# Blocks of four experts, sums left in PSUM, and another order of loads in the two FFNs of a three-layer kernel

## The chip, the cores and the metric

The kernel runs on all 8 cores of one Trainium2 chip. Each core takes half of the tokens of one of four sequences; there is no traffic between cores. The metric is device microseconds of the slowest core. PE is TensorE, DVE VectorE, ACT ScalarE, POOL GpSimd, SP the engine that here only issues DMAs.

## The reference, cut to what matters

```python
x = x + 0.5 * ffn(layernorm(x))      # first FFN: 1024 tokens on each core
x = x + attention(layernorm(x))      # 16 heads, causal, 2 null keys per head
x = x + 0.5 * ffn(layernorm(x))      # second FFN: 512 tokens on each core

def ffn(x):   # DM=128, 32 experts (e), 4 sets (s), expert size 32 (f); t: the 32 tokens of a group n
    logits = einsum('bntd,des->bntes', grouped, Wc) + bc + tie
    perm = (logits == max(logits, over t))            # each (e, s) picks one token of each group
    permuted = einsum('bntd,bntes->bnesd', grouped, perm)
    inner = relu(einsum('bnesd,esdf->bnesf', permuted, W1) + b1)
    result = einsum('bnesf,esdf->bnesd', inner, W2) + b2
    return einsum('bnesd,bntes->bntd', result, perm)
```

The null keys of attention are normalised too: the sum of their squares is needed once, for the 32 of them.

## The kernel before

`build` calls `ffn` (names `f1_`), `attention` and `ffn` again (`f2_`). Each is one block: every engine ends its part before the next begins. `ffn` is written once; `opening` is set in the first and `closing` in the second. A core has 8 tiles of 128 tokens in the first FFN (NG = 32 groups of 32 tokens) and 4 in the second (NG = 16). Each engine runs its own list of instructions in order; semaphores tie them.

An FFN in order: statistics (DVE, POOL), normalising (DVE, ACT), transposes and logits (PE, L234 and L239), the maximum and `permT` (DVE, L506 to L512), its transposes (`chosen`, L246; copied by ACT, `keep_perm`, L416), the gathering of tokens into `G` (`gather`, L255; copied by ACT and DVE, `keep_tokens`, L352), and then the two layers:

- F(j), `first(j)`, L270: the first layer of block j, which is INNER = 8 experts. 32 products, each with a 128x32 weight into one quarter of the partitions, 32 columns wide; the trace has two records for each fp32 product, so 64. The sums go to bank `H_BANKS[j]` of PSUM.
- A(j), L527: DVE adds the bias b1 and writes the result to `raw` in SBUF.
- The relu of the four sets, from `raw` into `hb`: three by ACT (L432), one by DVE (L531); in block 2 of the first FFN all four by ACT (`by_act`). Each takes 32 partitions by INNER*NG elements.
- S(j), `second(j)`, L287: the second layer, always OUTER = 4 experts, so two to a block: 4 products of 128x128 by 128 columns, 8 records. It waits for the relus of its block.
- K(j), `keep_results`, L367 (the last in the first FFN in two halves, L364): DVE adds b2 and writes `R`.

PE's order is F0 F1 fill S0 S1 F2 S2 S3 F3 S4 S5 S6 S7. DVE's is A0 A1 K0 K1 A2 K2 K3 A3 K4 to K7, with its relu behind each A. `keep_clock` (L84) are filler products of 128 columns, whose results nobody reads. Behind the layers come transposes of `R` (`turned`, L321), copies (L372), the scattering back (`give`, L328) and the addition to x (L544).

Loads are issued by SP in one queue. At the start: x in two halves, `choice`, `small`, `nk` (all three on `small_loaded`, and all waited for before the logits), W1 (2048 KB), b1, W2 (2048 KB), b2. After F1: the first part of `w_all`, 768 KB (L1413). After S0: its second part, 960 KB, and three loads of 512 KB for attention (L1416 to L1419). `w_all` is split into `wh` (ACT, `copy_high`, L1494: the first part behind block 2's relus, the second behind block 3's) and `wl` (POOL, L1455). POOL also zeroes `hb` (L1433, L1444, and `hb2` for the second FFN at the very end, L1456) and takes the inverse roots of the null keys' norms (L54 to L63), whose squares DVE sums (`square_null_keys`, L1461 to L1468) before A(0).

Of the kernel before, what the change touches and what calls it, by code (L numbers as in the profile page):

```python
# [86 lines left out]
def ffn(nc, x, tiles, ident, tie, weights, loaded, pre, hb, zeroed=None, opening=None, bn=None, bn_next=None, closing=None):  # L87
# [13 lines left out]
    INNER = 8  # L101
# [16 lines left out]
    by_act = lambda j: NS if opening and j == 2 else NS - 1  # L118
    with ExitStack() as ctx:  # L119
# [19 lines left out]
        raw = sb("raw", [P, NE, NG])  # L139
# [38 lines left out]
        h_bank = lambda j: ps[H_BANKS[j]][:, 0:INNER * TWICE * NG].rearrange("p (e n) -> p e n", e=INNER)  # L178
# [5 lines left out]
        if opening:  # L184
            @block.sync
            def _(sp):
                opening["sync"](sp)
                sp.wait_ge(h_full, 2)
                opening["sync_between"](sp)
                sp.wait_ge(r_full, 1)  # L190
                opening["sync_later"](sp)
# [24 lines left out]
        def _(pe):  # L216
# [14 lines left out]
            for q in range(PARTS):  # L231
                pe.wait_ge(z_ready[q], 1 if measured else 2)
                for t in range(SIZE):
                    ins = nc.tensor.transpose(ps[Z_BANKS[q]][:, P * t:P * t + P], z[:, SIZE * q + t, :], ident[:, :])  # L234
                ins.then_inc(zT_full, 1)
                if loaded and q == 0:
                    pe.wait_ge(loaded[0], 3 * 16)
                pe.wait_ge(zT_ready, q + 1)
                nc.tensor.matmul(ps[LOGIT_BANKS[q]][:, 0:SIZE * P], wc[:, :], zT[:, columns(q)], start=True, stop=True).then_inc(logits, 1)  # L239
            keep_clock(nc, ident, ps[7][:, 0:P], 2)  # L240
# [19 lines left out]
            keep_clock(nc, ident, ps[7][:, 0:P], 3)  # L260
# [45 lines left out]
            second_of(0)  # L306
            first(2)
            second_of(1)
            first(3)
            second_of(2)  # L310
            second_of(3)
# [63 lines left out]
        def _(act):  # L375
# [27 lines left out]
            else:  # L403
# [7 lines left out]
                turned_tokens(1)  # L411

# [13 lines left out]
            for j in range(INNER_STEPS):  # L426
# [3 lines left out]
                for s in range(by_act(j)):  # L430
                    rows = slice(F * s, F * s + F)
                    ins = nc.scalar.activation(hb[rows, mine, s, :], raw[rows, mine, :], ACT.Relu)  # L432
                ins.then_inc(h_by["act"], 1)
                if opening and j == 2:
                    opening["scalar_between"](act)
# [6 lines left out]
        def _(dve):  # L442
# [59 lines left out]
            if loaded:  # L502
                dve.wait_ge(loaded[0], 3 * 16)
# [12 lines left out]
            if opening:  # L516
                opening["vector_later"](dve)
# [5 lines left out]
            for j in range(INNER_STEPS):  # L523
# [3 lines left out]
                nc.vector.tensor_tensor(raw[:, mine, :], h_bank(j)[:, :, 0:NG], b1[:, mine].unsqueeze(2).to_broadcast([P, INNER, NG]), ALU.add).then_inc(raw_ready, 1)  # L527
                dve.wait_ge(raw_ready, j + 1)
                for s in range(by_act(j), NS):
                    rows = slice(F * s, F * s + F)  # L530
                    ins = nc.vector.tensor_scalar(hb[rows, mine, s, :], raw[rows, mine, :], 0.0, None, ALU.max)  # L531
# [800 lines left out]
def build(nc, d, out):  # L1332
# [9 lines left out]
    with ExitStack() as ctx:  # L1342
# [59 lines left out]
        def load(sp):  # L1402
# [4 lines left out]
            sp.dma_start(small[:, :], d["small"]).then_inc(small_loaded, 16)  # L1407
            sp.dma_start(nk[:, :, :], d["null_kv"].rearrange("h c d -> (h c) d").unsqueeze(1).to_broadcast([ROWS, 2, DH])).then_inc(small_loaded, 16)
            for to, name, loaded in ((w1, "W1", first_loaded), (b1, "b1", first_loaded), (w2, "W2", second_loaded), (b2, "b2", second_loaded)):
                sp.dma_start(to[:], d[name]).then_inc(loaded, 16)  # L1410

        def load_weights(sp):
            sp.dma_start(w_all[:, 0:HALF, :, :], d["w_qkv"][:, 0:HALF, :, :]).then_inc(qkv_loaded, 16)  # L1413

        def load_later(sp):
            sp.dma_start(w_all[:, HALF:, :, :], d["w_qkv"][:, HALF:, :, :]).then_inc(qkv_later_loaded, 16)  # L1416
# [18 lines left out]
        def make_attention_constants(pool):  # L1435
# [20 lines left out]
            nc.gpsimd.memset(hb2[:, :, :, :], 0.0)  # L1456

        def square_null_keys(dve):
            dve.wait_ge(small_loaded, 3 * 16)
            dve.wait_ge(ident_made, 1)  # L1460
            nc.vector.tensor_tensor(nsq[:, :], nk[:, 0, :], nk[:, 0, :], ALU.mult).then_inc(null_reduced, 1)  # L1461
            nc.vector.scalar_tensor_tensor(scales[:, :], qs_col[:, :], 8.0, ks_col[:, :], ALU.mult, ALU.mult)
            nc.vector.scalar_tensor_tensor(row_scales[:, :], qs[:, :], 8.0, ks[:, :], ALU.mult, ALU.mult)

            dve.wait_ge(null_reduced, 1)
            nc.vector.tensor_reduce(ns[:, :], nsq[:, :], AX.X, ALU.add).then_inc(null_reduced, 1)
            dve.wait_ge(null_reduced, 2)
            nc.vector.tensor_scalar(ns[:, :], ns[:, :], 1e-24, None, ALU.max).then_inc(null_squared, 1)  # L1468
# [27 lines left out]
        def first_high(act):  # L1496
            act.wait_ge(qkv_loaded, 16)
# [4 lines left out]
            "scalar_between": first_high,  # L1502
# [5 lines left out]
            "tokens": tokens,  # L1508
            "sync_between": load_weights,
            "sync_later": load_later,  # L1510
            "scalar": first_table,
            "vector_later": square_null_keys,
# [81 lines left out]
```

## Time and profile before

| | |
|---|---|
| median of 3 runs | 249.66 us (249.43 to 249.74) |
| the profiled execution itself | 250.04 us |
| span of its slowest core, number 6 | 248.3 us (all cores: 245.6 to 248.3) |
| busy, of the span | PE 93%, DVE 74%, ACT 63%, POOL 42% |
| first FFN, core 6 | 0 to 44.4 us |
| attention, core 6 | 44.4 to 220.6 us |
| second FFN, core 6 | 220.6 to 246 us, then the last store |
| landing after issue, core 6 | small 3.7 us, nk 4.3 (issued at 2.84), w_all 5.2 (768 KB), the three 512 KB loads 8.9 to 11.3 |
| ACT copies w_all into wh, core 6 | first part 1.47 us, second part 1.79 us from 34.29 |
| ACT copies the first turned tile, core 6 | at 36.74 |
| POOL, core 6 | zeroes half of hb, 1.81 us, 16.23 to 18.03; 13 steps of the inverse root 4.6 us; wl 3.45 and 4.30 us, the last ends at 40.46; leaves at 42.2 |
| DVE's five instructions on the null keys, core 6 | 19.59 to 20.31 |

Times are microseconds from the start of the core's span. A line of the timeline shows the start, the busy time, engine, source line, operation, what it writes and reads with shapes, the number of instructions merged (x), and in brackets how long the engine had been idle and what released it. "issue" there is a wait for nothing that the profile shows.

### The profile page before, as it was taken

What the parts mean: (1) busy time and instruction counts of PE and PEld (TensorE: products, weight loads), DVE (VectorE), ACT (ScalarE), POOL (GpSimd) and SP (SyncE); (2) the same over time, 40 slices, a digit from 0 to 9 for tenths busy, and PEclk for the clock granted to TensorE, in tenths of its full rate; (3) what the DMA queues carried; (4) which work ended last, traced back from release to release, by engine and by line L of the source; (5) the groups of instructions that cost most, each with busy time, mean ns of one, the idle gap of its engine ahead of it and who ended that gap; (6) DMA issues with size and microseconds to landing.
All of it is one profiled execution on the core that took longest, in us unless ns stands there. A gap on an engine that the chain in (4) does not pass through costs nothing. (4 is left out here: it accounts for less than half of the span.)

```text
span 248.3 us, 7313 instructions; the slowest of 8 cores (245.6 to 248.3 us)
## 1 busy us (share of the span) xinstructions
PE 230.9 (93%) x2777; PEld 202.0 (81%) x2777; DVE 184.0 (74%) x501; ACT 157.7 (63%) x409; POOL 104.2 (42%) x270
## 2 busy tenths in 40 slices
PE   6785999897988999999999999999999999977995
PEld 2475988797968979989988989988978888766894
DVE  3574468477688699989879799788989799265443
ACT  2544482655639959948949948948948858343421
POOL 7583177503568474672338138559046001010000
PEclk9999799889799999999999999999999999999999
DMA  7892790000000000000000000000000000000001
GB/s 151 263 301 90 243 293 12 1 3 0 0 0 3 4 1 3 1 3 0 3 4 0 0 4 0 4 4 0 3 0 3 0 3 4 3 1 1 5 3 42
DMA packets 3363, 9.04 MB, mean 36 GB/s; under 512 B 512, under 2 KB 2432, under 8 KB 3072
## 3 DMA queue, kind: packets, MB, share of 16 engines
q1 hardware_dynamic: 3328, 8.58, 11.6%
q8 instruction: 22, 0.36, 0.6%
q14 instruction: 13, 0.11, 0.2%
HBM read 8.31 MB, written 0.26 MB: 35 GB/s over the span
## 5 line engine op out<-in xcount | busy, mean ns | idle before, releaser
L1089 ACT ACTIVATE a_prob<-a_prob,a_neg_max 128x1024 f32<-128x1024 f32 (+3 forms) x64 | 53.3, 838 | 25.3 <-DVE a_neg_max L1211 25.2
L1211 DVE CUSTOM_DVE_ANT_0 a_prob<-a_ring,dist,a_null_min 128x512 f32<-128x512 f32 (+1 forms) x64 | 44.7, 740 | 8.0 <-PE a_ring L939 7.5
L947 PE MATMUL a_ring<-ident,a_prob 128*128 128x128 f32 x320 | 42.9, 275 | 0.7 <-ACT a_vectors L1110 0.7
L965 PE MATMUL a_outT<-a_probT,a_v 128*64 128x128 f32 x640 | 38.9, 275 | 0.0
L947 PEld LDWEIGHTS a_ring<-ident,a_prob 128*128 128x128 f32 x320 | 35.5, 140 | 3.7 <-issue 2.6
L965 PEld LDWEIGHTS a_outT<-a_probT,a_v 128*64 128x64 f32 x640 | 34.6, 137 | 4.2 <-issue 3.2
L1082 ACT COPY a_probT<-a_ring 128x512 f32<-128x512 f32 (+1 forms) x56 | 27.7, 558 | 4.1 <-PE a_ring L947 3.9
L824 POOL TENSOR_TENSOR a_unit<-a_vectors,a_rnorm 128x512 f32<-128x512 f32 x22 | 22.5, 1044 | 13.5 <-DVEq L1264 12.5
L854 POOL TENSOR_TENSOR a_square<-a_vectors 128x512 f32<-128x512 f32 x21 | 22.4, 1082 | 10.2 <-DVE a_probT L1197 4.7
L996 PE MATMUL a_ring<-wh,a_xh 128*128 128x256 f32 (+2 forms) x72 | 24.7, 344 | 0.0
L1197 DVE COPY a_probT<-a_ring 128x512 f32<-128x512 f32 (+1 forms) x40 | 22.2, 577 | 3.3 <-PE a_ring L947 3.2
L997 PE MATMUL a_ring<-wl,a_xh 128*128 128x256 f32 (+2 forms) x72 | 22.1, 307 | 0.0
L998 PE MATMUL a_ring<-wh,a_xl 128*128 128x256 f32 (+2 forms) x72 | 22.1, 306 | 0.0
L1211 DVE CUSTOM_DVE_ANT_0 a_prob<-a_ring,dist,a_half_min 128x512 f32<-128x512 f32 (+1 forms) x32 | 20.8, 674 | 1.3 <-PE a_ring L939 0.9
L935 PE MATMUL a_ring<-a_kh,a_qh 64*128 64x512 f32 (+1 forms) x96 | 19.9, 409 | 0.7 <-DVE a_neg_max L1211 0.5
L287 PE MATMUL f_ps<-hb,w 128*128 128x128 f32 x128 | 17.7, 298 | 0.4 <-ACT hb L432 0.4
L939 PE MATMUL a_ring<-a_kh,a_ql 64*128 64x512 f32 (+1 forms) x96 | 17.2, 351 | 0.0
L937 PE MATMUL a_ring<-a_kl,a_qh 64*128 64x512 f32 (+1 forms) x96 | 17.2, 352 | 0.0
L287 PEld LDWEIGHTS f_ps<-hb,w 128*128 128x128 f32 x128 | 16.4, 208 | 1.0 <-ACT hb L432 0.8
L432 ACT ACTIVATE hb<-f_raw 32x256 f32<-32x256 f32 (+1 forms) x25 | 9.1, 363 | 12.7 <-DVE f_raw L527 12.5
L1009 PE MATMUL a_ring<-ident,a_unit 128*128 128x128 f32 x96 | 14.9, 288 | 1.3 <-DVE a_unit L824 1.3
L1230 DVE SCALAR_TENSOR_TENSOR x<-a_ring,a_rtotal,x 128x128 f32<-128x128 f32 x56 | 15.7, 343 | 0.0
(180 smaller groups left out, 463.9 us busy)
## 6 DMA issues: line engine op xcount, KB each, us to landing
w<-in_W SPq DMA_DIRECT2D x2, 2048.0 KB, 13.7
w_all<-in_w_qkv SPq DMA_DIRECT2D x1, 960.0 KB, 8.0
w_all<-in_w_qkv SPq DMA_DIRECT2D x1, 768.0 KB, 5.2
x<-in_x SPq DMA_DIRECT2D x2, 256.0 KB, 3.5
wo<-in_w_out SPq DMA_DIRECT2D x1, 512.0 KB, 8.9
wqT<-in_w_qT SPq DMA_DIRECT2D x1, 512.0 KB, 9.7
dist<-in_dist SPq DMA_DIRECT2D x1, 512.0 KB, 11.3
out_x<-x SPq DMA_DIRECT2D x2, 128.0 KB, 1.8
```

Source lines behind the costliest of these rows:

```text
L287: ins = nc.tensor.matmul(r_bank(j)[:, P * k:P * k + P], w2[:, e, :], h, start=True, stop=True)
L824: ops.tensor_tensor(unit[:, g, :, :, :], vectors[pair % 2][:, g, :, :, :], rnorm[:, g, :, :].unsqueeze(3).to_broadcast([P, 4, 2, DH]), ALU ...
L854: nc.gpsimd.tensor_tensor(square[:, g, :, :, :], part, part, ALU.mult).then_inc(squared[g], 1)
L947: ins = nc.tensor.transpose(bank[:, P * (j % 4):P * (j % 4) + P], prob[t][:, h, P * j:P * j + P], ident[:, :])
L965: ins = nc.tensor.matmul(outT[own[h], P * t:P * t + P], v[pair % 3][:, j, own[h]], probT[t][:, h, P * j:P * j + P], start=(j == 0), stop=( ...
L996: nc.tensor.matmul(out, xh[:, c], high, start=True, stop=False)
L997: nc.tensor.matmul(out, xh[:, c], low, start=False, stop=False)
L998: ins = nc.tensor.matmul(out, xl[:, c], high, start=False, stop=True)
L1082: nc.scalar.copy(probT[t][:, h, c:e], bank[:, 0:e - c]).then_inc(freed[k], 1)
L1089: nc.scalar.activation(p, p, ACT.Exp, bias=neg_max[a][:, t, h:h + 1], scale=-1.0, accum_out=row_sum[a][:, t, h:h + 1]).then_inc(exp_done[t ...
L1197: nc.vector.tensor_copy(probT[t][:, h, c:e], bank[:, 0:e - c]).then_inc(freed[k], 1)
L1211: nc.vector.tensor_tensor_reduce(out=prob[t][:, h, first:end], in0=bank[:, 0:end - first], in1=dist[:, N - wide(t) + first:N - wide(t) + e ...
```

## The change

Both FFNs work in blocks of INNER = 4 experts: eight blocks, F(j) of 32 records, one S(j) to a block. A(j) adds b1 in place, in the PSUM bank of the sums, and the relus read PSUM. PE's order becomes F0 F1 fill S0 F2 S1 F3 S2 F4 S3 F5 S4 F6 S5 F7 S6 S7, and DVE's A0 A1 K0 A2 K1 A3 and so on. Three sets go to ACT and one to DVE; in block 0 of the second FFN two and two. In the second FFN two filler products behind the logits go, and three in front of the gathering become one.

In the first FFN also: the loads at the start are x, `choice`, the first part of `w_all` (now third), `small`, `nk`, W1, b1, the first half of W2, b2. The second half of W2 is issued when the gathering has ended, the second part of `w_all` after S1, and the last three after S5. The logits wait for `choice` alone. ACT copies the first part of `w_all` into `wh` right behind the second transposed half of the tokens, before `keep_perm(0)`. `hb2` is zeroed ahead of the null keys, whose squares POOL now takes and sums itself, in six halving additions.

```diff
-    INNER = 8
+    INNER = 4
-    by_act = lambda j: NS if opening and j == 2 else NS - 1
+    by_act = lambda j: NS - 2 if not opening and j == 0 else NS - 1
-        raw = sb("raw", [P, NE, NG])
+        h_bank = lambda j: ps[H_BANKS[j % len(H_BANKS)]][:, 0:INNER * TWICE * NG].rearrange("p (e n) -> p e n", e=INNER)
+        raw = lambda j: h_bank(j)[:, :, 0:NG]
                 opening["sync"](sp)
-                sp.wait_ge(h_full, 2)
+                sp.wait_ge(g_full[1], PER)
+                opening["sync_second"](sp)
+                sp.wait_ge(r_full, 2)
                 opening["sync_between"](sp)
-                sp.wait_ge(r_full, 1)
+                sp.wait_ge(r_full, 3 * STEPS // 4)
                 opening["sync_later"](sp)
                 if loaded and q == 0:
-                    pe.wait_ge(loaded[0], 3 * 16)
+                    pe.wait_ge(loaded[0], 16)
-            keep_clock(nc, ident, ps[7][:, 0:P], 2)
+            if opening:
+                keep_clock(nc, ident, ps[7][:, 0:P], 2)
             chosen(0)
-            keep_clock(nc, ident, ps[7][:, 0:P], 3)
+            keep_clock(nc, ident, ps[7][:, 0:P], 3 if opening else 1)
+                if loaded and j == STEPS // 2:
+                    pe.wait_ge(loaded[0], 2 * 16)
-            second_of(0)
-            first(2)
-            second_of(1)
-            first(3)
-            second_of(2)
-            second_of(3)
+            for j in range(INNER_STEPS):
+                second_of(j)
+                if j + 2 < INNER_STEPS:
+                    first(j + 2)
                 turned_tokens(1)
+                opening["scalar_early"](act)
-                    ins = nc.scalar.activation(hb[rows, mine, s, :], raw[rows, mine, :], ACT.Relu)
+                    ins = nc.scalar.activation(hb[rows, mine, s, :], raw(j)[rows, :, :], ACT.Relu)
-                if opening and j == 2:
-                    opening["scalar_between"](act)
-            if opening:
-                opening["vector_later"](dve)
-                nc.vector.tensor_tensor(raw[:, mine, :], h_bank(j)[:, :, 0:NG], b1[...]..., ALU.add).then_inc(raw_ready, 1)
+                nc.vector.tensor_tensor(raw(j), raw(j), b1[...]..., ALU.add).then_inc(raw_ready, 1)
-                    ins = nc.vector.tensor_scalar(hb[rows, mine, s, :], raw[rows, mine, :], 0.0, None, ALU.max)
+                    ins = nc.vector.tensor_scalar(hb[rows, mine, s, :], raw(j)[rows, :, :], 0.0, None, ALU.max)
...
+            sp.dma_start(w_all[:, 0:HALF, :, :], d["w_qkv"][:, 0:HALF, :, :]).then_inc(qkv_loaded, 16)
+            sp.dma_start(small[:, :], d["small"]).then_inc(qkv_loaded, 16)
+            sp.dma_start(nk[:, :, :], ...).then_inc(qkv_loaded, 16)
+            for to, name in ((w1, "W1"), (b1, "b1")):
+                sp.dma_start(to[:], d[name]).then_inc(first_loaded, 16)
+            sp.dma_start(w2[:, 0:NE // 2, :], d["W2"][:, 0:NE // 2, :]).then_inc(second_loaded, 16)
+            sp.dma_start(b2[:, :], d["b2"]).then_inc(second_loaded, 16)
+        def load_second(sp):
+            sp.dma_start(w2[:, NE // 2:, :], d["W2"][:, NE // 2:, :]).then_inc(small_loaded, 16)
         def load_weights(sp):
-            sp.dma_start(w_all[:, 0:HALF, :, :], d["w_qkv"][:, 0:HALF, :, :]).then_inc(qkv_loaded, 16)
+            sp.dma_start(w_all[:, HALF:, :, :], d["w_qkv"][:, HALF:, :, :]).then_inc(qkv_later_loaded, 16)
...
-            pool.wait_ge(small_loaded, 3 * 16)
+            pool.wait_ge(qkv_loaded, 3 * 16)
...
+            nc.gpsimd.memset(hb2[:, :, :, :], 0.0)
+            nc.gpsimd.tensor_tensor(nsq[:, :], nk[:, 0, :], nk[:, 0, :], ALU.mult).then_inc(null_reduced, 1)
+            nc.gpsimd.tensor_tensor(scales[:, :], qs_col[:, :], ks_col[:, :], ALU.mult).then_inc(null_reduced, 1)
+            nc.gpsimd.tensor_tensor(row_scales[:, :], qs[:, :], ks[:, :], ALU.mult).then_inc(null_reduced, 1)
+            pool.wait_ge(null_reduced, 3)
+            nc.gpsimd.tensor_scalar(scales[:, :], scales[:, :], 8.0, None, ALU.mult)
+            nc.gpsimd.tensor_scalar(row_scales[:, :], row_scales[:, :], 8.0, None, ALU.mult).then_inc(null_reduced, 1)
+            for n in range(DH.bit_length() - 1):
+                width = DH >> (n + 1)
+                nc.gpsimd.tensor_tensor(nsq[:, 0:width], nsq[:, 0:width], nsq[:, width:2 * width], ALU.add).then_inc(null_reduced, 1)
+                pool.wait_ge(null_reduced, 5 + n)
+            nc.gpsimd.tensor_scalar(ns[:, :], nsq[:, 0:1], 1e-24, None, ALU.max).then_inc(null_squared, 1)
...
         def first_high(act):
-            act.wait_ge(qkv_loaded, 16)
+            act.wait_ge(qkv_loaded, 3 * 16)
             copy_high(0)
```

## Rows read from the trace of the kernel before

**Rows 1.** Spans and mean granted clock of two of the eight cores.

```profile
core 3: 247.8 us, clock 0.991
...
core 6: 248.3 us, clock 0.979
```

**Rows 2.** Timeline of PE in the first FFN, core 6.

```profile
19.82 1.06 PE L270 MATMUL f_ps<-f_G,w 128*32 128x32 f32 x99 [0.18 <-DVE f_G L352]
23.38 0.45 PE L270 MATMUL f_ps<-f_G,w 128*32 128x32 f32 x29 [2.49 <-issue]
...
24.30 3.58 PE L287 MATMUL f_ps<-hb,w 128*128 128x128 f32 x16
...
35.37 0.39 PE L84 MATMUL f_ps<-ident 128*128 128x128 f32 x2
```

**Rows 3.** DMA traffic of core 6 between 20.9 and 21.3 us, by queue.

```profile
q8 instruction: 1, 0.02, 15.4%
```

**Rows 4.** Busy time by stretch, core 6: instructions, granted clock, DMA share, GB/s.

```profile
24.30:27.70 3.40, 3.40 (x18) 3.32 (x16) 0.99 (x3) 1.24 (x3) 1.24 (x4) 0.50 0.68 231
```

**Rows 5.** Timeline of PE in the first FFN, core 3.

```profile
20.20 1.06 PE L270 MATMUL f_ps<-f_G,w 128*32 128x32 f32 x99 [0.18 <-DVE f_G L352]
...
27.96 0.49 PE L287 MATMUL f_ps<-hb,w 128*128 128x128 f32 x3 [0.62 <-issue]
...
33.22 2.02 PE L287 MATMUL f_ps<-hb,w 128*128 128x128 f32 x16 [2.09 <-issue]
35.08 0.39 PE L84 MATMUL f_ps<-ident 128*128 128x128 f32 x2
```

**Rows 6.** DMA traffic of core 3 between 25.7 and 25.8 us, by queue.

```profile
q8 instruction: 1, 0.02, 57.6%
```

**Rows 7.** Timelines of DVE and of POOL, core 3.

```profile
29.65 3.47 DVE L531 TENSOR_SCALAR hb<-f_raw 32x256 f32<-32x256 f32 x1
...
29.53 3.44 POOL L1455 TENSOR_TENSOR wl<-w_all,wh 128x1536 fp32r<-128x1536 f32 x1 [3.00 <-ACT wh L1494]
```

**Rows 8.** Timeline of the second FFN's two layers, all engines, core 6.

```profile
230.54 1.31 PE L270 MATMUL f_ps<-f_G,w 128*32 128x32 f32 x128 [0.32 <-DVE f_G L352]
231.34 0.29 DVE L527 TENSOR_TENSOR f_raw<-f_ps,b 128x128 f32<-128x128 f32 x1 [0.94 <-PE f_ps L270]
231.66 1.92 ACT L432 ACTIVATE hb<-f_raw 32x128 f32<-32x128 f32 x6 [1.41 <-DVE f_raw L527]
...
232.66 2.05 PE L287 MATMUL f_ps<-hb,w 128*128 128x128 f32 x16 [0.16 <-ACT hb L432]
233.86 0.42 DVE L367 TENSOR_TENSOR f_R<-f_ps,b 128x256 f32<-128x256 f32 x1 [1.39 <-PE f_ps L287]
234.64 0.76 PE L270 MATMUL f_ps<-f_G,w 128*32 128x32 f32 x64
...
235.34 2.05 PE L287 MATMUL f_ps<-hb,w 128*128 128x128 f32 x16
...
241.69 0.39 PE L84 MATMUL f_ps<-ident 128*128 128x128 f32 x2
```

**Rows 9.** Groups of instructions by shape, core 6: count, busy us and mean ns, idle.

```profile
L367 DVE TENSOR_TENSOR f_R<-f_ps,b 128x512 f32<-128x512 f32 x7 | 4.8, 692 | 4.7 <-PE f_ps L287 4.6
...
L381 ACT COPY f_zT<-f_ps 128x512 f32<-128x512 f32 x2 | 1.2, 585 | 1.9 <-PE f_ps L234 1.9
...
L381 ACT COPY f_zT<-f_ps 128x256 f32<-128x256 f32 x2 | 0.7, 373 | 1.4 <-PE f_ps L234 1.4
```

**Rows 10.** Timeline around the gathering of the second FFN, all engines, core 6.

```profile
225.67 0.43 DVE L512 TENSOR_TENSOR f_permT<-f_L,f_top 128x256 f32<-128x256 f32 x1
...
226.74 0.37 ACT L416 COPY f_perm<-f_ps 128x256 f32<-128x256 f32 x1 [1.45 <-PE f_ps L246]
...
227.30 0.73 PE L255 MATMUL f_ps<-f_perm,f_z 32*128 32x128 f32 x16
```

**Rows 11.** Timeline of ACT in the first FFN, core 6.

```profile
14.08 0.58 ACT L416 COPY f_perm<-f_ps 128x512 f32<-128x512 f32 x1 [2.10 <-PE f_ps L246]
```

More of the change, by code:

```diff
@@ L177, in ffn @@
         turn = lambda j: ("act", "dve")[j % 2]
-        h_bank = lambda j: ps[H_BANKS[j]][:, 0:INNER * TWICE * NG].rearrange("p (e n) -> p e n", e=INNER)
+        h_bank = lambda j: ps[H_BANKS[j % len(H_BANKS)]][:, 0:INNER * TWICE * NG].rearrange("p (e n) -> p e n", e=INNER)
+        raw = lambda j: h_bank(j)[:, :, 0:NG]
         r_bank = lambda j: ps[R_BANKS[j % len(R_BANKS)]]
@@ L502, in _ @@
             if loaded:
-                dve.wait_ge(loaded[0], 3 * 16)
+                dve.wait_ge(loaded[0], 16)
             for q in range(PARTS):
@@ L526, in _ @@
                 mine = slice(INNER * j, INNER * j + INNER)
-                nc.vector.tensor_tensor(raw[:, mine, :], h_bank(j)[:, :, 0:NG], b1[:, mine].unsqueeze(2).to_broadcast([P, INNER, NG]), ALU.add).then_inc(raw_ready, 1)
+                nc.vector.tensor_tensor(raw(j), raw(j), b1[:, mine].unsqueeze(2).to_broadcast([P, INNER, NG]), ALU.add).then_inc(raw_ready, 1)
                 dve.wait_ge(raw_ready, j + 1)
@@ L1406, in load @@
             sp.dma_start(choice[:, :], d["choice"]).then_inc(small_loaded, 16)
[L1407 to L1410, printed above, removed]
+            sp.dma_start(w_all[:, 0:HALF, :, :], d["w_qkv"][:, 0:HALF, :, :]).then_inc(qkv_loaded, 16)
+            sp.dma_start(small[:, :], d["small"]).then_inc(qkv_loaded, 16)
+            sp.dma_start(nk[:, :, :], d["null_kv"].rearrange("h c d -> (h c) d").unsqueeze(1).to_broadcast([ROWS, 2, DH])).then_inc(qkv_loaded, 16)
+            for to, name in ((w1, "W1"), (b1, "b1")):
[4 more added lines that the diff above has]
+            sp.dma_start(w2[:, NE // 2:, :], d["W2"][:, NE // 2:, :]).then_inc(small_loaded, 16)
         def load_weights(sp):
-            sp.dma_start(w_all[:, 0:HALF, :, :], d["w_qkv"][:, 0:HALF, :, :]).then_inc(qkv_loaded, 16)
+            sp.dma_start(w_all[:, HALF:, :, :], d["w_qkv"][:, HALF:, :, :]).then_inc(qkv_later_loaded, 16)
         def load_later(sp):
-            sp.dma_start(w_all[:, HALF:, :, :], d["w_qkv"][:, HALF:, :, :]).then_inc(qkv_later_loaded, 16)
             sp.dma_start(wo[:, :, :], d["w_out"]).then_inc(attention_loaded, 16)
@@ L1455, in make_attention_constants @@
                 nc.gpsimd.tensor_tensor(wl[:, pairs, :, :], w_all[:, pairs, :, :], wh[:, pairs, :, :].bitcast(F32), ALU.subtract)
[L1456 to L1468, printed above, removed]
         def take_tokens(dve):
@@ L1501, in build @@
             "scalar_later": split_high,
-            "scalar_between": first_high,
+            "scalar_early": first_high,
             "sync": load,
@@ L1508, in build @@
             "tokens": tokens,
+            "sync_second": load_second,
             "sync_between": load_weights,
@@ L1511, in build @@
             "scalar": first_table,
-            "vector_later": square_null_keys,
         }
```

## The prediction

> **What bounds the kernel now.** I began with the spans of all cores: 245.6 to 248.3 us, core 6 slowest, cores 3 and 7 next [rows 1]. Then PE's timeline of the first FFN, core by core: cores 3 and 6 start F0 at nearly one time, and where they end the last S already decides their span. From there to the end core 6 takes 248.3 - 35.37 = 212.9 us and core 3 takes 247.8 - 35.08 = 212.7 [rows 1, 2, 5]. So the end of the first FFN's layers sets each core's span, and I sum for both cores.
>
> Three things delay it. First, PE stands still for 2.49 us in the middle of F1 on core 6, with nothing in the profile to wait for [rows 2]. It stops after 99 records of F. The traffic by queue shows why: a single block on the instruction queue moves at 21.0 us, when the loads of the start have drained, and PE goes on 2.4 us later [rows 2, 3]. In core 3 the next block moves at 25.7, behind the 768 KB of w_all, and PE goes on at 27.96, 2.2 later [rows 5, 6]. So a block queues behind loads already issued, and PE has it about 2.3 us after it moves. The Trainium skill ("Runtime: NRT & Kernel Launch", Instruction fetch mechanics) has instructions refilled in blocks of 256 by a DMA queue of the sequencer's own, the cost mostly hidden; here the trace agrees with the blocks (99 records are 198 instructions) but not with "hidden".
>
> Second, after that halt core 6's granted clock is 0.50 (the lower level, 1.2 GHz) from 24.3 to 27.7, and 16 records of S take 3.58 us instead of 2.05: 1.5 us lost [rows 2, 4, 8].
>
> Third, in core 3 the DVE relu of block 3 takes 3.47 us, and ends when POOL's wl, begun just before it, ends; PE idles 2.09 us for it [rows 5, 7]. Both read SBUF. By the Trainium skill ("SBUF — State Buffer", on the shared port pair) such a DVE operation waits for the whole POOL instruction; the row agrees.
>
> In the second FFN nothing stalls: the way there is the layers themselves, 11.15 us from F0 to the filler [rows 8].
>
> **Prices of the layers.** From rows 8: two S and one F with what lies between repeat every 235.34 - 232.66 = 2.68 us. The last six S with one F take 241.69 - 235.34 = 6.35, so four S take 3.67; less 0.1 into the filler, S = 0.89. F0 and F1 take 1.31 less the last record's 0.2, so F of eight experts is about 0.56, four 0.28. The rest, 2.68 - 1.78 - 0.56 = 0.34, is what going from S to F and back costs. I see its first half directly: F starts 1.98 after S, not 1.78 [rows 8]. The bounds of this step: 0 if it is bookkeeping, 0.34 if it goes with each alternation; nothing makes it a gain. I take 0.33. The Trainium skill ("TensorEngine Tiling (Array Packing)", Key Properties) says that changing the tiling mode drains TensorE, and F (128x32) and S (128x128) differ in it; this speaks against more alternations, and by it the sum is the one below, without it that of rival 3. Now there are 2 alternations in each FFN behind S0, afterwards 6.
>
> **Second FFN.** A(0) starts 0.80 after F0 starts; with half of F0, 0.52. A now takes 0.29 at 128 columns; at 64, and written to PSUM (no row shows that), between 0.16 and 0.29, I take 0.22, from K's slope of 692 to 420 ns for half the width [rows 8, 9]. ACT's relus now take 0.32 each [rows 8]; reading PSUM its copies go from 585 to 373 ns by halving [rows 9], so 64 columns are 0.21 to 0.32, I take 0.23. Two by ACT, two by DVE beside: S0 starts at 0.52 + 0.22 + 0.03 + 0.46 + 0.04 = 1.27, before 2.12. Then six rounds of 0.89 + 0.28 + 0.33 = 1.50, two S, and 0.1: 9.0 + 1.78 + 0.1. Sum 12.15 against 11.15: **1.0 us longer**. The chain over two rounds (S start to K start 1.20, K 0.42, A 0.22, three relus 0.69, handing over 0.1: 2.63) is under 3.0, so PE sets the pace.
> Filler: `permT` is ready at 226.10, ACT gets the transposes only at 226.74 and gathering starts at 227.30, 0.19 after its copy [rows 10]. Without two products and with one for three both delays nearly go: 0.33 us less. Bounds 0 and 0.4. Second FFN together: **+0.7**.
>
> **First FFN.** A is 128 columns: 0.29 (to 0.4 if writing PSUM costs). Relus by ACT: 0.26 (the copies' slope) to 0.32, I take 0.28 [rows 8, 9]. S0 starts 0.52 + 0.29 + 0.03 + 0.84 + 0.04 = 1.72 after F0. Two rounds of the chain: 1.20 + K 0.69 [rows 9] + 0.03 + A 0.29 + 0.03 + 0.84 + 0.04 = 3.12, against PE's 3.01: here the chain through DVE and ACT sets the pace, just. S1 follows S0 by 1.50, S7 follows S1 by 3 x 3.12; S7 and the way to the filler 1.0. F0 to filler: 1.72 + 1.50 + 9.36 + 1.0 = 13.6 us, if nothing stalls.
>
> The stalls. PE's stream reaches the same 99 records later: 64 of F0 and F1, 4 of filler, 8 of S0, 23 of F2, at F0 + 1.72 + 0.89 + 0.4 = F0 + 3.0, 22.8 us in core 6. The block asked for before that queues behind what is issued by then: 258 KB less than now (w_all's 768 KB are in, 1,024 of W2 out), at about 280 KB/us (the page's 263 to 301 GB/s) 0.9 us sooner: at 20.1, usable at 22.4. So the stall goes, with 0.4 us to spare. The second half of W2 is issued when the gathering ends, about 1.5 us before F0, 18.3; the block before the halt begins 256 instructions earlier, still in the gathering (F takes 198 of them, the filler ahead of it 20), so I take it as asked for at about 17.9. The load lands by about 24.5, and S4 needs it at F0 + 7.8, 27.6. b2 lands by about 21, S0 wants it at 21.5. Without the halt I take the clock to stay at 1.00. DVE's relu reads PSUM and POOL no longer meets it: at the one-input slope 0.29 instead of 0.22, beside ACT.
> Core 6: 19.82 + 13.6 = 33.4 instead of 35.37, **-1.96**. Core 3: 20.20 + 13.6 = 33.8 instead of 35.08, **-1.3**.
>
> **What is hidden.** ACT's copy of the first part of w_all (1.47 us) comes at 11.98, in an idle time of 2.10 us before `keep_perm` [rows 11]. It waits for w_all, small and nk: 1446 KB must be in, about 9 to 9.5 us, landed by 10.5 (nk landed at 7.1 behind 680 KB). If it lands after 12.6, each microsecond delays all. The second copy (1.79) ends about 34.8, when the first transposes of `R` want ACT (now 1.4 us after the filler starts, so 34.8); a few tenths late cost nothing, as the banks' six tiles keep PE busy 2.8 us. POOL: 1.8 us of zeroing sooner, 12 small steps of 0.2 to 0.4 us, 3.8 together, roots done about 29, wl at 32.8 and 39.4; it left at 42.2, so PE's end at 42 still covers it. ACT's scales want the squares at 32, ready at 23.6. DVE's 0.7 us on the null keys lay before A(0) by 0.4 and gave nothing. The last three loads go at F0 + 10.9, 30.7, and land about 38, before the block ends. W_all's second part is wanted at 33 and lands at 29.
>
> **Sum.** Core 6: 248.3 - 1.96 + 0.7 = 247.0; core 3: 247.8 - 1.3 + 0.7 = 247.2, now the slowest. 1.1 us less: 250.04 becomes 248.9. The profiled execution lay 0.38 above the median of 249.66, so **248.6 us**.
>
> **Rivals.**
> 1. *The instruction block falls behind the second half of W2* (the other side). Place: F2 of the first FFN. For: in core 3 a block came only after the load issued near it [rows 6]. Against: the request at 17.9 and the load at 18.3, only 0.4 us apart. Price: 1,024 KB at 280 KB/us, 3.6 us less 0.4 spare, so +3.2: slowest 250.4, median **251.8**. It turns the result from a stall of 1.1 us on.
> 2. *The clock falls all the same*, in the first FFN or in the second, whose filler is thinned. For: it fell in core 6 where PE had been thin [rows 4]. Against: core 3 shows 0.991 in spite of three stalls. Price 1.5: **250.1**.
> 3. *Alternating costs little*: the 0.34 belongs to waits. Second FFN: rounds of 1.31 by the chain (2.63 / 2), 11.3 in all, +0.15 - 0.33; first: S1 0.33 sooner. Another 1.2 us: **247.4**.
> 4. *No net change*: about 1 us of the first stall stays, 249.6; also if PSUM makes A and the relus dearer by 0.1 us each in eight chained rounds.
> 5. ACT's early copy waits for its load: 250.
>
> **Chances.** Forecast 0.46, rival 1 0.14, rival 2 0.11, rival 3 0.15, rival 4 0.10, rival 5 0.04. The likeliest case's own range is 247.9 to 249.3. The range of 247.0 to 250.8 leaves out rival 1 and a little below. A measurement of this kernel tells about 0.2% (0.5 us) from no change: faster 0.43 + 0.15 + 0.03 = 0.61, same 0.12, slower 0.27.
>
> **What would show it.** PE's timeline of the first FFN: no wait for "issue" in F2, clock 1.00, S0 1.7 us after F0, filler 13.6 after F0, DVE's relu never above 0.4. Second FFN: S0 1.3 after F0, rounds of 1.50, filler 12.15 after F0, gathering 0.3 earlier. Wrong, if rounds are 1.3 (alternating costs nothing), if PE halts over 1 us in F2 or S1 with an instruction block behind W2, or if a clock of 0.50 stands in either FFN on the slowest core.

## The result and the profile after

The changed kernel takes 249.12 us in the median (248.78 to 249.69), the kernel before with it 249.66; the ratio is 0.9979 with a 95% interval of 0.9969 to 0.9989. Timed again: 249.19 against 249.84, ratio 0.9981 (0.9966 to 0.9996). So it is faster by 0.5 to 0.65 us. The sign is that of the forecast, the size about half of it: 1.1 us were forecast off the 249.66. Some executions of a kernel fall into a slower state, with a lower clock on the cores of one die; every median here is over the others.

The profiled execution takes 249.06 us, 0.98 less than that of before (250.04). The spans of its cores, slowest and quickest among them, and core 6, where [rows 1] have 248.3:

```profile
core 1: 247.3 us, clock 0.993
...
core 4: 245.3 us, clock 0.999
core 5: 247.2 us, clock 0.986
core 6: 246.8 us, clock 0.993
```

The spread is 2.0 us. The timeline of PE in the first FFN of core 6 answers to [rows 2] (start, busy, line, tiles, count, idle before it):

```profile
19.85 0.76 PE L273 MATMUL f_ps<-f_G,w 128*32 128x32 f32 x64 [0.18 <-DVE f_G L355]
...
21.80 1.13 PE L292 MATMUL f_ps<-hb,w 128*128 128x128 f32 x8 [0.55 <-DVE hb L531]
22.85 0.46 PE L273 MATMUL f_ps<-f_G,w 128*32 128x32 f32 x32
23.24 1.16 PE L292 MATMUL f_ps<-hb,w 128*128 128x128 f32 x8
...
32.34 1.16 PE L292 MATMUL f_ps<-hb,w 128*128 128x128 f32 x8 [0.32 <-ACT hb L436]
33.34 0.39 PE L84 MATMUL f_ps<-ident 128*128 128x128 f32 x2
```

No line of it waits for "issue". S0 starts 1.95 us after F0, the filler 13.49 after F0, and this distance is 13.49 or 13.50 on all eight cores; before it lay between 13.44 and 15.57. The windows of the same core answer to [rows 4] (PE busy with its count, granted clock, DMA share, GB/s): the clock stays at the upper of its two levels.

```profile
22.00:24.00 2.00, 2.00 (x46) 1.00 0.91 369
24.00:26.00 2.00, 1.95 (x51) 1.00 0.10 37
```

The relus no longer meet GpSimd either. The timelines of DVE and of POOL in core 6, against [rows 7]: the relu takes 0.30 us in the middle of the 3.46 us of `wl`.

```profile
31.46 0.30 DVE L531 TENSOR_SCALAR hb<-f_ps 32x128 f32<-32x128 f32 x1
...
30.29 3.46 POOL L1471 TENSOR_TENSOR wl<-w_all,wh 128x1536 fp32r<-128x1536 f32 x1
```

It now reads PSUM instead of SBUF. The Trainium skill ("SBUF — State Buffer", Who interferes with whom) says that a VectorE instruction with at most one SBUF input, outside the two-port modes, does not contend with GpSimd. This row agrees, with 0.30 us instead of 3.47.

The second FFN of core 6, all engines, answers to [rows 8]:

```profile
227.85 0.75 PE L273 MATMUL f_ps<-f_G,w 128*32 128x32 f32 x64 [0.32 <-DVE f_G L355]
228.37 0.23 DVE L527 TENSOR_TENSOR f_ps<-f_ps,b 128x64 f32<-128x64 f32 x1 [0.67 <-PE f_ps L273]
...
228.64 0.44 ACT L436 ACTIVATE hb<-f_ps 32x64 f32<-32x64 f32 x2 [1.09 <-DVE f_ps L527]
228.64 0.47 DVE L531 TENSOR_SCALAR hb<-f_ps 32x64 f32<-32x64 f32 x2
...
229.26 1.13 PE L292 MATMUL f_ps<-hb,w 128*128 128x128 f32 x8
...
230.31 0.46 PE L273 MATMUL f_ps<-f_G,w 128*32 128x32 f32 x32
...
230.70 1.16 PE L292 MATMUL f_ps<-hb,w 128*128 128x128 f32 x8
...
238.09 2.29 PE L292 MATMUL f_ps<-hb,w 128*128 128x128 f32 x16
...
239.22 0.97 PEld L292 LDWEIGHTS f_ps<-hb,w 128*128 128x128 f32 x8 [0.16 <-ACT hb L436]
...
240.21 0.39 PE L84 MATMUL f_ps<-ident 128*128 128x128 f32 x2
```

F0 to filler is 240.21 - 227.85 = 12.36 us, before 11.15: 1.21 lost. From the first logits to F0 it is 6.34 us against 6.58: 0.24 won.

### The profile page after: what moved, and what is told of

It is laid out like the page before. It is cut to its first block and busy times, and to the rows that moved or that the text cites. A ratio compares the mean times of both kernels' runs of the same rounds, so it can differ in the third digit from the quotient of the medians.

```text
span 247.3 us, 7344 instructions; the slowest of 8 cores (245.3 to 247.3 us)
## 1 busy us (share of the span) xinstructions
PE 230.3 (93%) x2769; PEld 199.2 (81%) x2769; DVE 187.1 (76%) x514; ACT 160.0 (65%) x431; POOL 106.9 (43%) x282
## 3 DMA queue, kind: packets, MB, share of 16 engines
q1 hardware_dynamic: 3472, 8.58, 12.2%
## 5 line engine op out<-in xcount | busy, mean ns | idle before, releaser
L1089 ACT ACTIVATE a_prob<-a_prob,a_neg_max 128x1024 f32<-128x1024 f32 (+3 forms) x64 | 53.4, 838 | 25.8 <-DVE a_neg_max L1211 25.8
L436 ACT ACTIVATE hb<-f_ps 32x128 f32<-32x128 f32 (+1 forms) x47 | 11.4, 242 | 13.1 <-DVE f_ps L527 12.7
L292 PE MATMUL f_ps<-hb,w 128*128 128x128 f32 x128 | 18.4, 287 | 1.0 <-DVE hb L531 0.5
L292 PEld LDWEIGHTS f_ps<-hb,w 128*128 128x128 f32 x128 | 15.5, 191 | 2.3 <-ACT hb L436 1.0
L1009 PE MATMUL a_ring<-ident,a_unit 128*128 128x128 f32 x96 | 13.9, 274 | 1.3 <-DVE a_unit L824 1.2
```

What stands on the lines that cost most here:

```text
L292: ins = nc.tensor.matmul(r_bank(j)[:, P * k:P * k + P], w2[:, e, :], h, start=True, stop=True)
L1089: nc.scalar.activation(p, p, ACT.Exp, bias=neg_max[a][:, t, h:h + 1], scale=-1.0, accum_out=row_sum[a][:, t, h:h + 1]).then_inc(exp_done[t ...
```

## The experiments

The theory is the prediction's: PE halts where it reaches the edge of a block of instructions that still queues behind loads; the change removes these halts and pays for it in alternations. What no profile of one execution can tell is what each part brings to the slowest of eight cores, so besides the time I give for each kernel the middle core span (the median over all cores of all executions) and the slowest of the eight (the median over executions).

### Parts of the change

**Blocks of eight in the second FFN only**, all else as changed:

```
-    INNER = 4
+    INNER = 4 if opening else 8
-    by_act = lambda j: NS - 2 if not opening and j == 0 else NS - 1
+    by_act = lambda j: NS - 1
```

> The changed kernel with blocks of eight in the second FFN alone (sums still in PSUM, three relus by ACT and one by DVE in every block). Theory: the second FFN is longer after the change because PE goes from S to F and back six times instead of twice, and because S7 has no F to cover its relus; with blocks of eight its way from F0 to the filler falls from 12.37 us to about 11.2, the first FFN stays at 13.5, and the kernel takes 1.2 us less than the changed one: 247.9 (247.5 to 248.3). Rival, that the sums in PSUM are what costs: the way stays above 12.0 and the time at 249.0.

Measured 247.70 us, ratio 0.992 (0.9888 to 0.9951). PE's timeline of the second FFN, core 2:

```profile
227.28 1.31 PE L273 MATMUL f_ps<-f_G,w 128*32 128x32 f32 x128 [0.32 <-DVE f_G L355]
...
229.28 2.05 PE L292 MATMUL f_ps<-hb,w 128*128 128x128 f32 x16
231.26 0.76 PE L273 MATMUL f_ps<-f_G,w 128*32 128x32 f32 x64
...
238.31 0.39 PE L84 MATMUL f_ps<-ident 128*128 128x128 f32 x2
```

F0 to filler is 11.02 or 11.03 on every core, 1.33 under the changed kernel's, and the time fell by 1.4. So all of the second FFN's loss goes with its short blocks, the two-and-two split of block 0's relus included. This kernel beats both.

**The blocks and PSUM alone**, on the loads of the kernel before (the first ACT copy of `w_all` stands behind block 5):

```
-    INNER = 8
+    INNER = 4
-            second_of(0)
-            first(2)
...
+            for j in range(INNER_STEPS):
+                second_of(j)
+                if j + 2 < INNER_STEPS:
+                    first(j + 2)
...
```

> The kernel before with blocks of four and the sums in PSUM in both FFNs, but its own loads, null keys on DVE, filler of before, and ACT's first copy of w_all behind block 5's relus. Theory: PE's 99 records now end at F0 + 3.0, but the instruction block still waits for the old loads and moves at 20.3 to 21.0 us, so PE halts 0.3 to 1 us in F2; F0 to filler about 14.2 in the first FFN, 12.4 in the second, clock not lost: 249.9 (249.3 to 250.5), no faster than before. Rival, that the blocks alone bring the first FFN's gain: no halt, 13.5, and 249.3.

Measured 251.50, ratio 1.0066 (1.0041 to 1.0091): slower than either kernel. PE's timeline of core 6:

```profile
29.35 0.25 PE L270 MATMUL f_ps<-f_G,w 128*32 128x32 f32 x3 [1.03 <-issue]
...
33.48 2.05 PE L287 MATMUL f_ps<-hb,w 128*128 128x128 f32 x16 [0.80 <-ACT hb L430]
35.37 0.39 PE L84 MATMUL f_ps<-ident 128*128 128x128 f32 x2
```

The halt in F1 is gone, and the one of 0.3 to 1 us expected in F2 did not come either: the block moved at 19.4 to 20.6. But the next block, which moves at 26.9, now comes too late for the next boundary in F5 and costs 1.03 us (0.35 to 1.03 on seven of the cores). ACT's copy of `w_all`, which stands here ahead of the relus of blocks 6 and 7, costs 0.80 more on every core. So the first FFN takes 14.1 to 15.1 us, no less than before (13.4 to 15.6), and the second 1.2 more: the middle core span is 1.0 above before's, the slowest of eight 1.7. The time is 1.6 us above the expected 249.9. Up to 0.9 of that is the first FFN, for which 14.2 was expected; the rest was not traced.

**The loads alone** (with GpSimd's squares, the early copy and the thinner filler), blocks of eight, sums in SBUF:

```
-    INNER = 4
+    INNER = 8
-        raw = lambda j: h_bank(j)[:, :, 0:NG]
+        raw = sb("raw", [P, NE, NG])
...
```

> The changed kernel with blocks of eight and the sums copied to SBUF in both FFNs as before: the loads in five parts, the null keys on POOL, the early copy of w_all and the thinner filler are left. Theory: the instruction block moves at 18.2 to 19.9 and is usable 2.3 later, so PE halts about 0.7 us in F1 instead of 2.0 to 2.5; no second or third halt; F0 to filler about 12.3 us (9.4 from S0), the second FFN 11.15: 246.9 (246.3 to 247.6), faster than both kernels. Rival, that only blocks of four remove the halt: it stays at 2 us, the clock falls on some cores, F0 to filler 13.4 to 15, and 248.2 or more.

Measured 249.48, ratio 0.9983 (0.9955 to 1.001). The expectation missed by 2.6 us, and the reason is one core. PE's timeline of core 6:

```profile
23.16 0.45 PE L273 MATMUL f_ps<-f_G,w 128*32 128x32 f32 x29 [2.25 <-issue]
...
24.08 3.38 PE L292 MATMUL f_ps<-hb,w 128*128 128x128 f32 x16
...
34.69 0.39 PE L84 MATMUL f_ps<-ident 128*128 128x128 f32 x2
```

Here the block moved at 20.7, PE halted 2.25 us and the clock fell behind it: it is 0.56 from 24 to 27, and the 16 records of S0 and S1 take 3.38 us for 2.05. Its span is 247.2 us. Five other cores took 11.87 or 11.88 us from F0 to the filler, one of them after a halt of 0.64, and the seven others have spans of 243.1 to 244.7. The kernel waits for the one. On the same core VectorE's last relu, from SBUF, begins at 31.46 beside a `wl` of 29.12 to 32.58 and takes 1.27 us, where its first took 0.29: the changed loads alone do not end that contention.

**Loads and PSUM, blocks of eight**:

```
-    INNER = 4
+    INNER = 8
-    by_act = lambda j: NS - 2 if not opening and j == 0 else NS - 1
+    by_act = lambda j: NS - 1
```

> As e3, but the sums stay in PSUM (blocks of eight in both FFNs). Theory: within 0.2 us of e3, 246.9, as PSUM costs A and the relus nothing; if POOL's wl meets DVE's relus in e3 (a relu above 1 us on some core), e3 is the slower by up to 1 us and this one keeps 12.3. Rival, that the in-place sum in PSUM costs: A above 0.45 us for 256 columns and this kernel slower than e3 by 0.5 or more.

Measured 248.38, ratio 0.9925 (0.9896 to 0.9955). Again one core, core 3, with a span of 246.8 us, its block moving at 20.75:

```profile
23.02 0.45 PE L273 MATMUL f_ps<-f_G,w 128*32 128x32 f32 x29 [2.03 <-issue]
...
23.94 3.58 PE L292 MATMUL f_ps<-hb,w 128*128 128x128 f32 x16
```

The five cores whose S0 no halt delays take 11.66 or 11.67 us: 1.83 *less* than with blocks of four. This is the finding of the four runs. The short blocks of the first FFN save no work, they cost 1.8 us on every core. What they buy is that PE reaches the first boundary at F0 + 3.2 instead of F0 + 1.1, so that no core halts.

The halt alone does not pay for them. Core 2 of the kernel before halted 2.01 us:

```profile
23.33 0.45 PE L270 MATMUL f_ps<-f_G,w 128*32 128x32 f32 x29 [2.01 <-issue]
...
24.26 1.95 PE L287 MATMUL f_ps<-hb,w 128*128 128x128 f32 x16
```

It took 13.44 us from F0 to the filler, core 4 with 2.02 took 13.46, no more than any core of the changed kernel; in both the clock was 1.00 from 24 to 27. The four others with halts of 2.02 to 2.57 had a clock of 0.51 to 0.61 there and took 15.0 to 15.6. The remaining two, cores 3 and 7, took 14.9, with the relu held up by `wl`. So against the kernel before, the first FFN gains where the clock had fallen or VectorE had waited. Why a halt of 2.02 is followed by the low clock in one core and not in another, no run shows.

**The null keys' squares on VectorE again**:

```
+            if opening:
+                opening["vector_later"](dve)
...
```

> The changed kernel with the null keys' squares and the two products of scales on VectorE again, ahead of the first bias addition of the first FFN, as before the change. Theory (they lie in VectorE's idle time before F0 ends, and GpSimd has slack): S0 stays at F0 + 1.95, F0 to filler at 13.5, slowest core and time within 0.3 us of the changed kernel, 249.1. Rival (they lie on the path to the first addition): S0 0.3 to 0.7 later and the time up by as much, 249.4 to 249.8.

249.19 us, S0 at F0 + 1.95 and the filler at F0 + 13.49: the theory holds. Moving them was worth nothing that can be measured.

### Where the block of instructions waits

**W2's second half later, on the kernel before**, nothing else (its load leaves the start, and S4 waits for it):

```
                 opening["sync"](sp)
+                sp.wait_ge(g_full[1], PER)
+                opening["sync_second"](sp)
...
```

> The kernel before with one edit: W2's second half is issued by SyncE after the gathering, not at the start; blocks of eight and sums in SBUF stay. Theory (the halt in F1 is the wait for a block of instructions that stands in line behind the loads of the start): the first block moves at 18.2 to 19.9 in place of 19.55 to 21.1, and the halt falls from 2.0 to 2.6 us to 0.2 to 1.3 us; first FFN F0 to filler 12.5 to 13.8 on the cores that took 14.9 to 15.6, time 248.6 (247.8 to 249.4). Rival (the block's arrival is set by TensorE's own progress and not by the loads): it moves at 19.5 or later on most cores, the halt stays above 1.8, time 249.8.

The first half of the theory is met and more: the first block moves at 17.6 to 18.6 us in all cores, and F1 runs through. But the time is 250.09, ratio 1.0015 (0.9992 to 1.0038), neither the theory's nor for the rival's reason. PE's timeline of core 3:

```profile
19.64 1.35 PE L272 MATMUL f_ps<-f_G,w 128*32 128x32 f32 x128 [0.18 <-DVE f_G L356]
...
29.53 0.49 PE L291 MATMUL f_ps<-hb,w 128*128 128x128 f32 x3 [2.76 <-issue]
```

and the traffic of that core from 26.8 to 26.9 us, by queue (packets, MB, share):

```profile
q8 instruction: 1, 0.02, 71.3%
```

The halt has moved one boundary on, from F1 to the last three records of S3 (the expectation of the next kernel counts S by blocks and calls it S1). There the next block now stands behind the megabyte that was taken from the start, besides `w_all`, which was ahead of it before ([rows 6]). Cores 1 and 2, whose second block moved at 22.9, went from F0 to the filler in 12.3 us; the other six, at 25.9 to 27.6, needed 14.9 to 16.3.

**W2 in a quarter, a quarter and a half**, on the changed kernel with blocks of eight:

```
-            sp.dma_start(w2[:, 0:NE // 2, :], d["W2"][:, 0:NE // 2, :]).then_inc(second_loaded, 16)
+            sp.dma_start(w2[:, 0:NE // 4, :], d["W2"][:, 0:NE // 4, :]).then_inc(second_loaded, 16)
...
+            sp.wait_ge(first_loaded, 2 * 16)
+            sp.dma_start(w2[:, NE // 4:NE // 2, :], d["W2"][:, NE // 4:NE // 2, :]).then_inc(first_loaded, 16)
...
```

> The changed kernel with blocks of eight experts again in both FFNs (sums in PSUM), and W2 loaded as a quarter at the start and a quarter and a half after the gathering. Theory (a block of instructions that is due stands in line behind the loads issued before it, and PE runs on about 2.3 us after it moves): the first block moves at 17.3 to 18.6 on all cores, PE is at the boundary F0 + 1.1 us later, so the halt in F1 is 0 to 0.7 us and none is over 1; but what was taken from the start stands before the second boundary, S1 with three records left: there a halt of 0 to 1 us on some cores, first FFN F0 to filler 11.7 to 12.8, time 246.6 (246.0 to 247.6). Rival (the second block comes as late as in the kernel before with W2's half loaded late, at 26 to 27.6): halts of 2 to 2.8 us in S1 on most cores, F0 to filler 14 to 15, time 248.5 to 249.5.

249.30 us, ratio 0.9965 (0.9937 to 0.9992): the theory's 246.6 is missed and the time is the rival's, though not by halts on most cores. The first block moved at 18.2 to 19.1, the second at 24.4 to 27.8. Six cores halted 0.35 to 1.66 us in S3 and took 12.2 to 13.5 us from F0 to the filler; two, with halts of 3.36 and 3.64, took 16.6 and 16.8. PE's timeline of core 4:

```profile
21.37 0.45 PE L273 MATMUL f_ps<-f_G,w 128*32 128x32 f32 x29 [0.75 <-issue]
...
29.95 0.56 PE L294 MATMUL f_ps<-hb,w 128*128 128x128 f32 x3 [3.36 <-issue]
```

with its second block in the traffic of 27.5 to 27.6:

```profile
q8 instruction: 1, 0.02, 58.8%
```

29.95 - 27.5 = 2.4 us once more. By these two runs the loads' order sets the halts: bytes taken out ahead of one boundary stand ahead of the next. The Trainium skill ("Runtime: NRT & Kernel Launch", Instruction fetch mechanics) says that instructions come in blocks of 256 and the cost is mostly hidden; the distance from F1's edge to S3's (29 + 4 + 16 + 64 + 13 = 126 records, 252 instructions of those that the profile counts) is close to a block; the halts of up to 3.64 us are not hidden.

### Two blocks of four, then eight

```
-    INNER = 4
+    SIZES = (4, 4, 8, 8, 8) if opening else (8, 8, 8, 8)
```

> The changed kernel with blocks of 4, 4, 8, 8, 8 experts in the first FFN and 8, 8, 8, 8 in the second. Theory (what a short block buys is only that TensorE reaches the first boundary of its instruction blocks at F0 + 3.2 us, after the block has come; all later short blocks only cost turns): first FFN F0 to filler 11.9 (11.7 to 12.4) on all cores with no halt at the first boundary, second FFN 11.03, core spans 243.5 to 244.5 on all eight, time 246.2 (245.7 to 246.9), under both kernels. Rival (with fewer turns TensorE reaches the second boundary before its block, which moves at 23.4 to 24.5, and halts there for 0.5 to 2 us on the cores that gather late): a halt of over 0.3 us in the rows of some cores, F0 to filler 12.5 to 14 there, time 247 to 248.

247.43, ratio 0.9912 (0.988 to 0.9943), the lowest time here, though only 0.3 under that of blocks of eight in the second FFN, with intervals that overlap. In the first FFN the theory is met on seven cores: F0 to filler 11.83 to 11.98 us, no halt. Core 0 took 12.44, with a halt at the second boundary, as the rival has it:

```profile
27.43 0.49 PE L294 MATMUL f_ps<-hb,w 128*128 128x128 f32 x3 [0.45 <-issue]
```

The time is 1.2 above the expected 246.2, in the rival's range, but such halts are too small for that: against the kernel with blocks of eight in the second FFN alone, 1.66 us less in the first FFN brought 0.3 us in all. The loss is behind it. From the first FFN's filler to the second's F0 cores 3, 4 and 5 took 196.0 to 196.2 us, against 193.7 on the changed kernel's cores 4 and 7. With it goes a clock that stays low longer, in the attention's opening. Windows of core 5 of this kernel:

```profile
47.00:49.00 2.00, 2.00 (x11) 2.00 (x11) 0.89 (x2) 0.77 (x2) 0.00 (x0) 0.50 0.00 0
49.00:51.00 2.00, 2.00 (x12) 2.00 (x11) 1.28 (x4) 1.17 (x4) 0.00 (x0) 0.50 0.00 0
```

and of core 5 of the changed kernel, timed again:

```profile
49.00:51.00 2.00, 2.00 (x19) 2.00 (x17) 1.29 (x4) 1.25 (x4) 0.00 (x0) 0.92 0.00 0
```

Both fall to 0.50 there, but one is back by 51 and the other not, and it handles 12 matmuls instead of 19 in those 2 us. PE had idled 0.85 us for ACT's `a_prob` before. Core 6, at 1.00 again by 47, has the shortest span, 243.4, core 5 the longest, 245.7. That idle time is not needed for it. In core 0 of the changed kernel, timed again, PE waits for no `a_prob` there, and the clock is 0.50 just as long:

```profile
45.00:47.00 2.00, 2.00 (x11) 2.00 (x11) 0.68 (x3) 1.44 (x6) 0.52 (x1) 0.50 0.00 0
49.00:51.00 2.00, 2.00 (x11) 2.00 (x11) 1.14 (x2) 0.53 (x2) 0.00 (x0) 0.50 0.00 0
```

Its way from filler to F0 is 195.35 us. What sets how long the clock stays low is open; of the profiled executions three cores here, and one or none of the changed kernel's, are at 0.50 from 49 to 51.

### What alternating costs

The second FFN of the changed kernel with its order regrouped to three alternations:

```
                 second_of(j)
-                if j + 2 < INNER_STEPS:
+                if closing and j % 2 == 0 and j + 3 < INNER_STEPS:
+                    first(j + 2)
+                    first(j + 3)
+                if opening and j + 2 < INNER_STEPS:
                     first(j + 2)
```

> The changed kernel with TensorE's order in the second FFN alone regrouped: S0, F2 F3, S1 S2, F4 F5, S3 S4, F6 F7, S5 S6, S7, three alternations in place of six, nothing added or taken. Theory (the price of the second FFN is in the turn from second-layer to first-layer matmuls and back, some 0.3 us each): F0 to filler falls from 12.37 us by three turns to 11.4 (11.2 to 11.6) on all cores, the first FFN stays at 13.5, and the time falls by 0.9. Rival (the price is in waits for additions, relus and for keeps of shorter blocks, S7's above all): F0 to filler stays at 12.2 to 12.6 and the time stays within 0.3. A third outcome: longer first-layer stretches let the keeps fall behind and S waits, 12.8 or more.

12.02 us instead of 12.37, and 248.94 us in all: 0.2 to 0.3 under the changed kernel. The way lies between theory and rival, the time is the rival's. PE's timeline of core 6 shows why:

```profile
230.45 2.05 PE L292 MATMUL f_ps<-hb,w 128*128 128x128 f32 x16
232.43 0.76 PE L273 MATMUL f_ps<-f_G,w 128*32 128x32 f32 x64
233.13 2.05 PE L292 MATMUL f_ps<-hb,w 128*128 128x128 f32 x16
...
238.31 1.16 PE L292 MATMUL f_ps<-hb,w 128*128 128x128 f32 x8 [0.46 <-ACT hb L439]
```

Two S and two F in one turn take 2.68 us, in two turns 2 x 1.475 = 2.95: a turn saved is 0.27 us saved, close to the theory's price, 0.8 for three. But VectorE's list has K5 ahead of A7, and K5 needs S5, which in this order runs behind F7. VectorE's timeline, K5 and A7:

```profile
237.00 0.42 DVE L373 TENSOR_TENSOR f_R<-f_ps,b 128x256 f32<-128x256 f32 x1 [0.86 <-PE f_ps L292]
237.34 0.22 DVE L530 TENSOR_TENSOR f_ps<-f_ps,b 128x64 f32<-128x64 f32 x1
```

So A7 starts only at 237.34, though F7 ends by 235.9, PE waits 0.46 us for the relus behind it, and 0.35 remain of 0.8. The alternations do cost about 0.3; I had overlooked what the order of before covers.

### The changed kernel again

> The changed kernel once more, unedited, for its distribution over cores and executions beside more executions of the kernel before. Theory (the forecast's fault was to take the excess of one profiled execution of before, 0.38 us, off the changed kernel too, while the excess belongs to long halts that the changed kernel doesn't have): median 249.1 (248.9 to 249.3), the slowest of eight spans at 247.4 and all cores within 245.5 to 248.0; before at 249.7 to 249.8 with its slowest of eight at 248.0 and a wider spread of cores. Rival (the forecast was right and the first timing was an unlucky draw): median 248.4 to 248.8.

249.19 (12 executions, 248.9 to 249.4), slowest of eight 247.5; before 249.84 (25 executions, 248.8 to 251.5), slowest of eight 248.1. The theory holds, the rival falls: the quickest executions of both are alike, and what the changed kernel lacks are the long ones. All kernels side by side, in us, the distances from the profiled execution:

```
kernel                        F0 to filler,    core span,  slowest   time
                              first / second   middle      of eight
before                        13.4-15.6/11.15  246.6-247.1 248.1     249.8
after                         13.5 / 12.4      246.8       247.4     249.1
  squares on VectorE          13.5 / 12.4      246.8       247.5     249.2
  three turns in second FFN   13.5 / 12.0      246.5       247.3     248.9
  eight in second FFN         13.5 / 11.0      245.4       245.9     247.7
  4, 4, 8, 8, 8; eight        11.8-12.4 / 11.0 244.6       245.7     247.4
  eight in both               11.7-14.6 / 11.0 244.2       246.7     248.4
  eight in both, sums in SBUF 11.9-14.8 /11.15 244.5       247.7     249.5
  eight in both, W2 in three  12.2-16.8 / 11.0 245.3       247.6     249.3
blocks and PSUM alone         14.1-15.1 / 12.4 248.1       249.8     251.5
W2's half later, on before    12.3-16.3 /11.15 247.0       248.4     250.1
```

Read the last two columns against the third. With blocks of eight in both, the middle core is 2.6 us quicker than the changed kernel's and the slowest only 0.7. In every row the time is the slowest of eight plus 1.6 to 1.8. In the row of W2's half later one core, core 1, took 11.66 in the second FFN.

## Why the prediction was right in its parts and wrong in its size

**First FFN.** Forecast F0 to filler 13.6, measured 13.49, on all cores; no halt, clock 1.00, relu 0.30, all as told. Inside it two terms were off and cancelled: S0 at 1.95 instead of 1.72 (A starts 0.63 after F0, not 0.52, and each handing over is 0.08 to 0.09, not 0.03 to 0.04), and S0 to S7 10.54 instead of 10.86. That the sum came out within 0.1 is partly luck. Core 6: forecast end 33.4, measured 33.34. The margin at the first boundary was larger than told: the block moved at 19.5 in core 6, forecast 20.1.

**Second FFN, mis-sized.** Forecast +1.0, measured +1.21. S0 at 1.41 instead of 1.27 (+0.14); six rounds 8.83 instead of 9.0 (-0.17); S6, S7 and the way to the filler 2.12 instead of 1.88 (+0.24). Of the last, 0.16 is a wait of S7's weight load for block 7's relus, which no first-layer block covers; the term "two S, and 0.1" has no room for it. The way from the logits to F0 became 0.24 shorter instead of 0.33. Together the FFN lost 0.97 instead of 0.7.

**From one execution to the median: the step that failed.** The sum was made on two cores of one profiled execution and gave 247.2 for core 3, the slowest, and 247.0 for core 6. The profile after has 246.7 and 246.8 there and 247.3 on core 1, and 250.04 became 249.06 for a forecast 248.9. So the slowest span came out nearly as told, but on another core, and that is partly luck. Then 0.38 was taken off, because the profiled execution of before lay so far above its median. That excess was not a constant of profiling. The profile of after lies 0.06 *below* its median, so this step makes 0.44 of the 0.56 us between 248.56, the unrounded forecast, and 249.12.

Over 25 and 28 executions the slowest core of before has a median of 248.1. So [rows 1] show a core 0.2 above the usual slowest, one with both a long halt and the low clock; and no core of the changed kernel has either in its first FFN, so no such excess could be taken off again. The slowest core went from 248.1 to 247.4 or 247.5, 0.65 us less; the forecast had 1.1. The difference, 0.45, is as large as the 0.2 of this step and the 0.27 of the second FFN together. For the second FFN the run with blocks of eight there shows that its length reaches the time in full; the 0.2 is worked out from medians and was not tried by itself.

**What the sum did not see.** It took what lies between the two FFNs as fixed, but for the filler. On core 6 the way from the first filler to the second F0 went from 195.17 to 194.51 us, 0.66 less where 0.33 was forecast, and over the cores of the changed kernel it is 193.7 to 194.7: on cores 4 and 7, the shortest, the clock does not fall in the attention's opening. No term of the sum holds this.

The halts differ from core to core and from execution to execution, with when the block moves. The prediction priced two cores of one execution. To ask what the halts are worth, one has to ask how often *any* of eight cores has a long one. The loads alone show it: most cores gained over 2 us, the slowest 0.4.

**The rivals.** 1: not seen; W2's second half delayed no block past its boundary here, though the two runs on the loads show the mechanism real when boundaries come sooner. 2: no low clock in either FFN. 3: refuted by 0.27 us per alternation. 4: no stall stayed, and PSUM did not lengthen the way: with blocks of eight A takes 0.43 us in PSUM and 0.42 into SBUF, VectorE's relu 0.43 instead of 0.29, but S0 came 0.11 sooner. 5: ACT's early copy lay in idle time; nothing waited.

Open: how much of the 1.1 us between the two kernels with blocks of eight in both FFNs is PSUM. In the distances PSUM gives 0.2 in the first and 0.1 in the second; the rest may be which cores' blocks came late in ten and eleven executions.

## What to carry to other kernels

On eight cores a stall that hits one core at random costs the program most of its length (with the loads alone the slowest of eight is at 247.7, the middle at 244.5), and a cure may slow every core if it takes away the tail: look at all cores' spans, not only at the slowest one's trace, and don't carry the excess of one profiled execution over to the other kernel. A cure for one boundary should be cut to that boundary: here the short blocks were needed for the first 3 us of the first FFN only. Each further turn cost 0.33 us in the second FFN (12.36 - 11.03 over four) and 0.55 in the first (13.49 - 11.83 over three), though of the latter only 0.3 in all showed in the time. Moving a load away from one block of instructions puts it ahead of the next.

## What the hardware showed unexpectedly

PE runs on 2.3 to 2.4 us after a block of instructions moves (20.7 to 23.16, 20.75 to 23.02, 26.9 to 29.35, 27.5 to 29.95; once 2.7, 26.8 to 29.53), whether the halt is 0.6 or 3.6 us long. The same block in the same kernel moves anywhere within 2.6 us across cores (18.16 to 20.75 with loads and PSUM and blocks of eight). And long halts can be paid twice: after 2.03 us the 16 records of S0 and S1 took 3.58 us instead of 2.05, but after 2.01 and 2.02 in cores 2 and 4 of the kernel before only 1.95.
